# Earlier first weight loads, transfers of the first section in thirds of a unit, and new places for a recurrence woven into a mixture of experts

## What was changed

The first two weight loads (`w13`, 0 and 1) are issued from ScalarE's queue right behind the small constants, ahead of the token copies; the other weight loads, on SyncE's queue, wait until the second group of tokens has landed. The scatters and gathers of section 0, 24 each, no longer go in bursts of four at the start of a unit: transfer i waits for the end of the down products of an earlier unit where i % 3 is 0, and for the end of the up products where i % 3 is 2. They are spread so over 8 units in place of 6. The routed sum's four transposes get a gap between them, in which pieces of the recurrence can stand. All places in the three tables and the steps that transfers wait for are new, and there are 18 drain units in place of 10.

```diff
-N_DRAIN = 10
+N_DRAIN = 18
...
             for q in range(NXT):
                 load_x(q)
+            sp.wait_ge(s_x[1], 16)
             for n in range(N_ACT_LOADS, NSTAGE):
                 load_weight(n)
...
+            def third(first, i):
+
+                if i % 3 == 0:
+                    pool.wait_ge(s_down, first + i // 3 - DOWN_LAG)
+                elif i % 3 == 2:
+                    pool.wait_ge(s_up, first + i // 3 + 1)
...
                 for k in range(TOPK):
+                    if n == 0:
+                        third(SCATTER_AT[0][0], j * TOPK + k)
                     after_step(SCATTER_STEP, n, j, k)
...
                 for k in range(TOPK):
+                    if n == 0:
+                        third(GATHER_AT[0][0], j * TOPK + k)
                     after_step(GATHER_STEP, n, j, k)
...
-                                if not paced and u.i > 0 and n not in steps:
+                                if not paced and n > 0 and n not in steps:
                                     pool.wait_ge(s_up, min(u.i, N_UNITS))
...
+            for n in range(N_ACT_LOADS):
+                src, _, a, k, w = conv_parts(CONV[n])
+                act.dma_start(stage[:, n].rearrange("p (k w) -> p k w", k=k), src).then_inc(s_stage[n], 16)
...
             for q in range(NXT):
                 for i in range(2):
                     x_high(q, i)
-                src, _, a, k, w = conv_parts(CONV[q])
-                act.dma_start(stage[:, q].rearrange("p (k w) -> p k w", k=k), src).then_inc(s_stage[q], 16)
...
-            def sum_routed(q, kc):
+            def sum_routed(q, kc, gap):
 
                 for j in range(GROUP):
+                    if j > 0:
+                        gap()
```

Of the tables, TensorE's places around the last unit, 151 (everything from 152 on is drain):

```diff
 PE_AT = {
...
-    (151, 3): ((HIGH, 231),), (151, 5): ((STEP, 231),), (151, 11): ((HIGH, 232),), (151, 12): ((STEP, 232),),
-    (151, 19): ((HIGH, 233),), (152, 0): ((STEP, 233),), (152, 5): ((HIGH, 234),), (153, 0): ((STEP, 234),),
...
+    (151, 5): ((HIGH, 227),), (151, 7): ((STEP, 227),), (151, 14): ((HIGH, 228),), (151, 15): ((STEP, 228),),
+    (152, 5): ((HIGH, 229), (STEP, 229), (HIGH, 230), (STEP, 230), (HIGH, 231), (STEP, 231), (HIGH, 232), (STEP, 232),),
```

More of the change, by code:

```diff
@@ L118 @@
[L118 to L122, removed]
@@ new lines @@
+    (44, 2): ((FILL, 4), (FILL, 5), (HIGH, 8), (STEP, 8),), (44, 8): ((HIGH, 9),), (44, 9): ((STEP, 9),),
+    (44, 14): ((HIGH, 10), (STEP, 10),), (44, 15): ((HIGH, 11), (STEP, 11),), (45, 3): ((HIGH, 12),),
+    (45, 4): ((STEP, 12),), (45, 10): ((HIGH, 13),), (45, 11): ((STEP, 13),), (46, 3): ((HIGH, 14),),
+    (46, 4): ((STEP, 14),), (46, 11): ((HIGH, 15),),
+    (46, 12): ((STEP, 15), (FILL, 6), (FILL, 7), (HIGH, 16), (STEP, 16),), (47, 9): ((HIGH, 17),),
+    (47, 10): ((STEP, 17),), (48, 4): ((HIGH, 18),), (48, 5): ((STEP, 18),), (48, 11): ((HIGH, 19),),
@@ new lines @@
+    (48, 12): ((STEP, 19), (HIGH, 20),), (48, 13): ((STEP, 20),), (49, 6): ((HIGH, 21),), (49, 7): ((STEP, 21),),
+    (50, 1): ((HIGH, 22),), (50, 2): ((STEP, 22),), (50, 6): ((HIGH, 23), (STEP, 23),),
+    (50, 8): ((FILL, 8), (FILL, 9), (HIGH, 24), (STEP, 24),), (51, 2): ((HIGH, 25),), (51, 3): ((STEP, 25),),
+    (51, 10): ((HIGH, 26),), (51, 11): ((STEP, 26),), (51, 12): ((HIGH, 27),), (51, 13): ((STEP, 27),),
+    (52, 6): ((HIGH, 28),), (52, 7): ((STEP, 28),), (53, 1): ((HIGH, 29),), (53, 2): ((STEP, 29),),
@@ new lines @@
+    (67, 9): ((STEP, 53),), (67, 14): ((HIGH, 54), (STEP, 54),),
+    (67, 15): ((HIGH, 55), (STEP, 55), (FILL, 16), (FILL, 17), (HIGH, 56), (STEP, 56),), (69, 13): ((HIGH, 57),),
+    (70, 2): ((STEP, 57),), (70, 10): ((HIGH, 58),), (70, 11): ((STEP, 58),), (71, 3): ((HIGH, 59),),
+    (71, 4): ((STEP, 59),), (71, 11): ((HIGH, 60),), (71, 12): ((STEP, 60),), (72, 2): ((HIGH, 61), (STEP, 61),),
+    (72, 9): ((HIGH, 62),), (72, 10): ((STEP, 62),), (73, 4): ((HIGH, 63),), (73, 5): ((STEP, 63),),
@@ new lines @@
+    (73, 7): ((FILL, 18), (FILL, 19), (HIGH, 64), (STEP, 64),), (74, 4): ((HIGH, 65),), (74, 5): ((STEP, 65),),
+    (74, 8): ((HIGH, 66),), (74, 9): ((STEP, 66),), (75, 3): ((HIGH, 67),), (75, 4): ((STEP, 67),),
+    (75, 11): ((HIGH, 68),), (75, 12): ((STEP, 68),), (76, 6): ((HIGH, 69),), (76, 7): ((STEP, 69),),
+    (77, 2): ((HIGH, 70),), (77, 3): ((STEP, 70),), (77, 10): ((HIGH, 71),), (77, 11): ((STEP, 71),),
+    (78, 1): ((FILL, 20), (FILL, 21), (HIGH, 72), (STEP, 72),), (78, 7): ((HIGH, 73),), (78, 8): ((STEP, 73),),
@@ new lines @@
+    (103, 9): ((STEP, 127),), (103, 11): ((FILL, 34), (FILL, 35), (HIGH, 128), (STEP, 128),),
+    (103, 18): ((HIGH, 129),), (104, 1): ((STEP, 129),), (104, 7): ((HIGH, 130),), (104, 8): ((STEP, 130),),
+    (104, 18): ((HIGH, 131),), (104, 19): ((STEP, 131),), (105, 7): ((HIGH, 132),), (105, 8): ((STEP, 132),),
+    (105, 16): ((HIGH, 133),), (105, 17): ((STEP, 133),), (106, 4): ((HIGH, 134),), (106, 5): ((STEP, 134),),
+    (106, 16): ((HIGH, 135), (STEP, 135),), (106, 21): ((HIGH, 136),), (107, 1): ((STEP, 136),),
@@ new lines @@
+    (107, 10): ((HIGH, 137),), (107, 12): ((STEP, 137),), (107, 20): ((HIGH, 138),), (107, 21): ((STEP, 138),),
+    (108, 7): ((HIGH, 139), (FILL, 36), (FILL, 37), (STEP, 139),), (108, 14): ((HIGH, 140),),
+    (108, 15): ((STEP, 140),), (109, 5): ((HIGH, 141),), (109, 6): ((STEP, 141),),
+    (109, 14): ((HIGH, 142), (STEP, 142),),
+    (109, 15): ((HIGH, 143), (STEP, 143), (FILL, 38), (FILL, 39), (HIGH, 144), (STEP, 144),),
+    (110, 1): ((HIGH, 145),), (110, 2): ((STEP, 145),), (110, 7): ((HIGH, 146),), (110, 8): ((STEP, 146),),
@@ new lines @@
+    (110, 16): ((HIGH, 147),), (110, 17): ((STEP, 147),), (111, 4): ((HIGH, 148),), (111, 6): ((STEP, 148),),
+    (111, 13): ((HIGH, 149),), (111, 14): ((STEP, 149),), (112, 0): ((HIGH, 150),), (112, 1): ((STEP, 150),),
+    (112, 8): ((HIGH, 151),), (112, 9): ((STEP, 151),),
+    (112, 13): ((FILL, 40), (FILL, 41), (HIGH, 152), (STEP, 152),), (113, 4): ((HIGH, 153),),
+    (113, 5): ((STEP, 153),), (114, 3): ((HIGH, 154),), (114, 4): ((STEP, 154),), (114, 10): ((HIGH, 155),),
+    (114, 12): ((STEP, 155), (HIGH, 156),), (114, 13): ((STEP, 156),), (115, 4): ((HIGH, 157),),
@@ new lines @@
+    (120, 5): ((STEP, 167),), (120, 8): ((FILL, 44), (FILL, 45), (HIGH, 168), (STEP, 168),),
+    (120, 13): ((HIGH, 169),), (121, 1): ((STEP, 169),), (121, 7): ((HIGH, 170),), (121, 8): ((STEP, 170),),
+    (121, 12): ((HIGH, 171),), (121, 13): ((STEP, 171),), (122, 6): ((HIGH, 172), (STEP, 172),),
+    (122, 12): ((HIGH, 173),), (123, 1): ((STEP, 173),), (123, 7): ((HIGH, 174),), (123, 8): ((STEP, 174),),
+    (124, 2): ((HIGH, 175),), (124, 3): ((STEP, 175),), (124, 6): ((FILL, 46), (FILL, 47), (HIGH, 176), (STEP, 176),),
@@ new lines @@
+    (130, 6): ((HIGH, 187),), (130, 7): ((STEP, 187),), (130, 14): ((HIGH, 188),), (130, 15): ((STEP, 188),),
+    (131, 5): ((HIGH, 189),), (131, 7): ((STEP, 189),), (131, 17): ((HIGH, 190),), (131, 18): ((STEP, 190),),
+    (132, 7): ((HIGH, 191),), (132, 9): ((STEP, 191),),
+    (136, 3): ((FILL, 48), (FILL, 49), (FILL, 50), (FILL, 51), (HIGH, 192), (STEP, 192),), (136, 9): ((HIGH, 193),),
+    (136, 10): ((STEP, 193),), (136, 18): ((HIGH, 194),), (136, 19): ((STEP, 194),), (137, 6): ((HIGH, 195),),
@@ new lines @@
+    (137, 7): ((STEP, 195),), (137, 14): ((HIGH, 196),), (137, 16): ((STEP, 196),), (137, 22): ((HIGH, 197),),
+    (138, 1): ((STEP, 197),), (138, 7): ((HIGH, 198), (STEP, 198),), (138, 16): ((HIGH, 199),),
+    (138, 17): ((STEP, 199),), (139, 3): ((HIGH, 200), (FILL, 52), (FILL, 53), (STEP, 200),),
+    (139, 9): ((HIGH, 201),), (139, 10): ((STEP, 201),), (139, 12): ((HIGH, 202),), (139, 13): ((STEP, 202),),
+    (139, 19): ((HIGH, 203),), (140, 0): ((STEP, 203),), (140, 6): ((HIGH, 204),), (140, 7): ((STEP, 204),),
@@ new lines @@
+    (140, 18): ((HIGH, 205),), (140, 20): ((STEP, 205),), (141, 3): ((HIGH, 206),), (141, 4): ((STEP, 206),),
+    (141, 16): ((HIGH, 207),),
+    (141, 17): ((STEP, 207), (FILL, 54), (FILL, 55), (HIGH, 208), (STEP, 208), (HIGH, 209),),
+    (141, 21): ((STEP, 209),), (142, 8): ((HIGH, 210),), (142, 10): ((STEP, 210),), (142, 12): ((HIGH, 211),),
+    (142, 13): ((STEP, 211),), (143, 6): ((HIGH, 212),), (143, 7): ((STEP, 212),), (144, 1): ((HIGH, 213),),
+    (144, 2): ((STEP, 213),), (144, 9): ((HIGH, 214),), (144, 10): ((STEP, 214),), (145, 4): ((HIGH, 215),),
@@ new lines @@
+    (45, 7): ((GATE, 14), (STATE, 14), (Z, 4),), (46, 1): ((GATE, 15),), (46, 2): ((STATE, 15), (Z, 5), (GATE, 16),),
+    (46, 6): ((STATE, 16),), (46, 7): ((GATE, 17), (STATE, 17),), (47, 1): ((GATE, 18),), (47, 2): ((STATE, 18),),
+    (48, 1): ((GATE, 19),), (48, 2): ((STATE, 19), (GATE, 20),), (48, 6): ((STATE, 20),),
+    (48, 7): ((GATE, 21), (STATE, 21),), (49, 1): ((GATE, 22),), (49, 2): ((STATE, 22),),
+    (49, 7): ((GATE, 23), (STATE, 23), (GATE, 24), (STATE, 24),), (50, 2): ((GATE, 25),),
@@ new lines @@
+    (57, 2): ((GATE, 38), (STATE, 38), (GATE, 39), (STATE, 39), (GATE, 40),), (57, 3): ((STATE, 40),),
```

(136 more changed lines are left out.)

439 lines of the change are left out of this document (125 added, 314 removed), and 20 rows, old and new, of tables (GATHER_STEP, OUT_AT, SCATTER_STEP).

## The program it belongs to

```python
shared = silu(xf @ w1) * (xf @ w3) @ w2                    # hidden 512
s = sigmoid(concat([xf, tf], -1) @ router_W)
_, topk_idx = top_k(s + router_bias, 2)                     # gates: the chosen s, normalised
h = gelu(einsum('nc,ech->enh', xf, W1e), approximate=False) # hidden 256
y = einsum('enh,ehc->enc', h, W2e)
x = x + (shared + einsum('ne,enc->nc', combine, y)) / 3
def step(h, z_t):                                           # 256 steps, one after the other
    gate = sigmoid(h @ Wh.T + z_t @ Wz.T + b)
    return tanh(h * (1 - alpha) + gate * z_t)
out = x + scan(step, cond, x over time)
```

## Baseline

| what | value |
|---|---|
| median of three runs | 903.39 us |
| profiled execution, its time | 910.68 us |
| profiled execution, its span | 908.8 us |
| mean granted clock of TensorE | 0.914 |
| PE busy | 753.4 us (83%) |
| DVE busy | 558.3 us (61%) |
| ACT busy | 474.5 us (52%) |
| POOL busy | 265.8 us (29%) |

### Profiler output for the unedited kernel

How to read it: one execution, slowest core, us unless ns; L and a number is a source line. 1 busy time by engine, 2 the same in 40 slices (tenths; PEclk the granted TensorE clock), 3 DMA queues, 4 the chain that set the end, 5 groups by cost and what they waited for, 6 DMA issues and landing times.

```text
span 908.8 us, 23849 instructions
## 1 busy us (share of the span) xinstructions
PE 753.4 (83%) x8562; PEld 518.7 (57%) x8562; DVE 558.3 (61%) x2014; ACT 474.5 (52%) x1347; POOL 265.8 (29%) x284
## 2 busy tenths in 40 slices
PE   4978878749889887889878889897899998889753
PEld 3533567514768743678646777444688644576342
DVE  4865642308765567765657686776676566865744
ACT  4734544504557643556745566554666644566432
POOL 1056055053333045333045004555003055000200
PEclk8997989959989989999998999999999999999965
DMA  8732879562587563358768844345266227032100
GB/s 283 252 122 78 258 206 259 144 177 70 100 208 178 140 170 101 106 151 209 156 143 163 163 110 143 111 128 141 58 141 170 94 69 183 25 77 101 58 25 24
DMA packets 167106, 124.83 MB, mean 137 GB/s; under 512 B 119346, under 2 KB 147796, under 8 KB 166996
## 3 DMA queue, kind: packets, MB, share of 16 engines
q1 hardware_dynamic: 151076, 79.20, 36.3%
q0 software_dynamic: 14368, 41.96, 14.8%
q10 hardware_dynamic: 1552, 2.15, 0.7%
HBM read 39.90 MB, written 55.84 MB: 105 GB/s over the span
## 4 chain that ended last, share of the span: by engine, by line
PE 55%; DVE 18%; ACT 10%; issue 7%; DMA 6%; another core or an unknown queue 2%; SPq 2%; POOL 0%; DVEq 0%; ACTq 0%; POOLq 0%
PE bank L1682 52%; DMA xe<-x_slots_even 2%; DVE hid_low L1450 2%; DVE taken L1501 2%; DVE pre L1504 2%; ACT th L1198 2%; ACT hs_high L1206 2%; PE bank L1879 2%; DVE r_sum L1469 1%; DVE full L1443 1%; DVE r_part L1465 1%; PE bank L1814 1%; DVE zq L1483 1%; DMA y_got<-in_L_cond_w_dram 1%
## 5 line engine op out<-in xcount | busy, mean ns | idle before, releaser
L1682 PE MATMUL bank<-xe,w1e_high 128*128 128x128 f16 x1360 | 223.7, 225 | 9.6 <-issue 4.3
L1682 PE MATMUL bank<-xs,w_high 128*128 128x512 f16 x512 | 176.4, 395 | 14.4 <-DVE w_low L1620 6.2
L1682 PE MATMUL bank<-xe,w1e_low 128*128 128x128 f16 x680 | 149.8, 224 | 1.6 <-issue 1.5
L1198 ACT ACTIVATE th<-bank 128x64 f32<-128x64 f32 x256 | 56.8, 222 | 163.7 <-PE bank L1682 155.2
L1501 DVE SCALAR_TENSOR_TENSOR taken<-th,zq 128x64 f32<-128x64 f32 x256 | 58.3, 228 | 133.7 <-ACT th L1198 126.7
L1450 DVE TENSOR_TENSOR hid_low<-full,hid_high 128x512 f16<-128x512 f32 (+1 forms) x152 | 103.0, 678 | 52.3 <-ACT hid_high L1151 26.3
L1682 PEld LDWEIGHTS bank<-xe,w1e_high 128*128 x1360 | 119.4, 100 | 26.2 <-issue 14.5
L1682 PE MATMUL bank<-hs_high,gwt_high 128*128 128x32 f16 x1024 | 80.3, 180 | 50.0 <-ACT hs_high L1206 44.4
L1682 PEld LDWEIGHTS bank<-hs_high,gwt_high 128*128 128x128 f16 x1024 | 66.1, 99 | 94.0 <-ACT hs_high L1206 75.8
L1206 ACT ACTIVATE hs_high<-pre 128x64 f16<-128x64 f32 x256 | 65.3, 255 | 86.1 <-DVE pre L1504 72.1
L1682 PE MATMUL bank<-xs,w_low 128*128 128x512 f16 x256 | 101.1, 395 | 1.7 <-issue 1.6
(11 more groups left out here) (156 smaller groups left out, 1729.1 us busy)
## 6 DMA issues: line engine op xcount, KB each, us to landing
y_slots_even<-y_pair SPq DMA_DIRECT2D x45, 256.0 KB
y_slots_odd<-y_pair SPq DMA_DIRECT2D x37, 256.0 KB
x_res<-in_x_dram SPq DMA_DIRECT2D x16, 512.0 KB
out_dram<-o_tok SPq DMA_DIRECT2D x32, 256.0 KB
x_tok<-in_x_dram SPq DMA_DIRECT2D x14, 512.0 KB
x_slots_even<-zeros POOLq DMA_DIRECT2D x1, 4096.0 KB, 16.8
x_slots_odd<-zeros POOLq DMA_DIRECT2D x1, 4096.0 KB, 14.4
y_got<-in_L_cond_W1e_dram SPq DMA_DIRECT2D x4, 512.0 KB, 6.2
```

What stands on the lines that cost most here:

```text
L1198: nc.scalar.activation(flat3(th[:, s % 2]), gate_sums(s), ACT.Tanh, scale=0.5 / UP).then_inc(s_th, 1)
L1682: return pe.matmul(out_ap, w, mov, start=start, stop=stop, skip_group_check=True)
```

## Timing with the edit

The edit cost 0.6% of the run time.

| | before | after |
|---|---|---|
| median of 17 runs each, timed side by side | 903.97 us (897.28 to 910.86) | 908.73 us (903.05 to 920.31) |
| ratio to before, 95% interval | | 1.006 (1.0032 to 1.0087) |
| profiled execution: time, span | 910.68 us, 908.8 us | 908.82 us, 906.9 us |

The kernel became 0.6% slower. The time lies inside the predicted range, and the direction is wrong. The ratios in this text are taken over the fast runs alone and differ by up to 0.4% from the quotients of the medians beside them. The execution of before that was profiled took 6.7 us more than its median, so the two spans do not show the difference; what follows compares stages, and several traces of each stage.

The account below looks back on a forecast made before the run. TensorE was taken to set the pace almost everywhere, with idle time touched only at the start, section 0's transfers and the tail. The terms -3 - 8 + 2 + 3 = -6 us gave 898 us, range 888 to 909 us.

Parts of the forecast that it names:

- the new places as neutral: Across the rest of the kernel: the remaining new places, and the gaps in the routed sum, were taken to cost nothing.
- Thinner transfers give back a third of the idle time: Section 0's scatters and gathers: spreading them should return a third of 25 us of TensorE idle time, some 8 us.
- the earlier first weights: Start of the kernel: the first weight, issued near the start instead of at 5.47 us, lands earlier; gain 3 us.
- the late last scatter: Section 0: last scatter goes out at the end of unit 14, not in unit 12; takes back perhaps 2 us.
- The tail: After unit 151: steps 229 to 255 remain instead of 233 to 255; 7.3 us at most, 3 us counted.
- The prediction's way to the other side: Whole kernel: pacing gives nothing, late scatter and four steps cost fully, about 911 us; slower by over 0.5%: chance 0.20.

## Looking back

### Why the prediction was wrong

The main cause of the slowdown is GpSimd's gathers in sections 1 and 4, which lost their spacing: they now go out in unbroken rows, and beside such rows TensorE, ScalarE and VectorE come to a standstill together. The kernel with the early weights and section 0's new pacing alone, and every piece of the recurrence at its old place, took 0.9962 of the time before; dropping only those gathers' waits from it took it to 1.0162. Spacing the gathers again by thirds of a unit, with every piece at its new place, took the changed kernel from 1.006 to 0.9984. In the longest standstill, of 6.5 us, ScalarE and VectorE waited for semaphore increments of TensorE's that came 12.1 and 13.3 us after the recorded end of its instructions; why a row of gathers delays them stays open.

- **The prediction took the new places as neutral. This step failed.** The new places alone, without the early weights and without section 0's new pacing, made the kernel 1.0117 times as long (924.48 us against 911.15 us). The reason is not where the pieces of the recurrence stand. A gather is spaced by waiting for a step of the recurrence, and the gathers of section 1 can wait for no step past 47, since step 48 needs their own results. The new places run the steps ahead: in the traces step 47's gate is reached at 342.9 us, where with the old places and the same start and pacing it is at 350.6 us, while unit 60 starts later (339.1 against 335.1 us). So the steps named are past when the gathers come, and the last 8 of 24 name no step at all (2 before). In section 4, 17 of 24 name none (10 before), and step 191's gate is reached at 733.7 us against 740.3 us. The full diff shows the entries of -1 (no step) in those tables, and the prediction did not ask what had been spacing these transfers.

- **"Thinner transfers give back a third of the idle time" was right as a mechanism,** and it was applied to section 0 only. Beside section 0's gathers, units 32 to 40 took 58.3 us instead of 64.9. The same mechanism, run backwards in sections 1 and 4 by the same change, cost time there: units 56 to 64 took 64.9 us where the old places with the same start and pacing took 61.3, and units 128 to 136 took 48.2 instead of 43.1; a second trace of the same instructions showed 67.2 and 49.0 us. Counted from the traces as times over 0.8 us in which none of the three engines is busy, units 56 to 64 and 128 to 140 hold none in both traces of the kernel before, and 2.8 and 4.2 us after the change, 6.6 and 7.2 us with the new places alone, and 4.4 and 7.6 us with the old places and the dropped waits.

- **The prediction counted 3 us from the earlier first weights: the size was right, the gain was lost.** The first shared product came 3.3 us earlier (12.75 us instead of 16.05). Together with the thinner scatters unit 15 came 9.8 us earlier (93.2 us instead of 103.0). But the experts of section 0 wait for the last scatter and for the load behind it, and that load, 13.57 us long, ended at 106.20 us where it had ended at 106.55 us. TensorE waited 10.8 us at that point where it had waited 1.3 us. The prediction saw the late last scatter and priced it at 2 us; it took back all of the scatters' share and all of the start, some 9 us.

- **The tail was named and its size underrated, but it is not the cause.** The prediction counted 3 us for four more steps behind the last unit. From unit 151 to the last step the kernel took 59.3 us instead of 49.4, 9.9 us more, where 7.3 us was given as the most. Unit 151 came earlier by 11.9 us in return (840.4 us instead of 852.3), since fewer steps stand before it. With the old places put back from unit 136 on, the tail was 49.5 us again, and the kernel took 1.0109 of the time before, no less.

- **The prediction's way to the other side gave nearly the time (911 us) by luck.** It said that idle time belongs to each transfer and not to its burst, so that pacing gives nothing, while the late last scatter and the longer tail cost their full price. The late scatter and the tail did cost more than forecast, but its main reason is wrong: spacing the same gathers of section 1 took units 56 to 64 from 64.9 to 57.1 us.

- **What stays open.** The early weights and section 0's pacing alone gave 0.9962 of the time before, about 3.5 us. The lead of that kernel, 7.4 us at unit 64, had shrunk to 2.1 us at unit 151, and which wait took it back was not tested. Nor was a kernel tried in which section 4's gathers are really spaced with the new places: they run behind the units whose thirds should have spaced them. And the stages of the single traces do not add up to the measured loss: against that same kernel the whole change lost 5.9 us from unit 40 to 136 (533.2 against 527.3 us) and won the same back from there to the last step (137.2 against 143.1 us), so the size of the loss rests on the medians and ratios and not on these stages.

### What to carry to other kernels

Where a transfer's wait serves only to space it, its worth hangs on the wait ending late: work moved ahead of it removes the spacing without any line of the transfer being touched. So, when places are worked out anew, look at the issuing queue's starts in the trace after, and look for unbroken rows; pace such transfers by something that can't run ahead of them. And before pricing time won ahead of a load, follow the chain from that load back: if it hangs on the last transfer of a paced row, only that transfer's time counts.

### What the runs showed of the hardware

- Beside rows of indirect transfers launched by GpSimd without a break, one every 1.26 us, TensorE, ScalarE and VectorE came to a standstill together. In two traces with such rows, one with the old places put back from unit 136 on and one with the old places and the dropped waits, the standstills over 2 us beside the gathers of sections 1 and 4 began 4 to 17 us after the row's start, held for 2.6 to 6.5 us, and ended within 2.2 us of the row's end. In the first of them the last launch ended at 363.64 us, and ScalarE, TensorE and VectorE began again at 363.37, 364.02 and 366.30 us. The length of the row alone does not settle it: a row of 8 transfers over 10 us (351.31 to 361.45 us, with the early weights and section 0's pacing alone) caused no standstill, and one as long (352.2 to 362.6 us, with the waits dropped) caused one of 3.3 us.
- What ScalarE and VectorE wait for in such a standstill is TensorE. In the five traces with such rows there are 14 standstills over 1.5 us in units 56 to 64 and 128 to 140; each ends when an increment of a semaphore arrives that only TensorE raises, 3.6 to 12.1 us after the recorded end of TensorE's instruction (351.20 and 363.35 us in the longest one). Over each whole trace the median of that delay is 0.014 us. The same shows in the kernel before, beside the scatters of section 0: idle times of 15.6 us on VectorE and 15.5 us on ScalarE end with increments at 77.52 and 77.60 us, whose instructions are recorded as ended at 67.73 and 71.21 us; after the change the first of these came 0.04 us behind its instruction. The profile models the ends of matmuls, so whether the products themselves ended late or only the increments is not settled, nor how GpSimd's rows delay them. No packet of instructions moved on the DMA queues during the longest standstill.
- The Trainium skill says on its page "Trainium Architecture — The Big Picture", in the section on what this means for kernel authors, that among the engines only VectorE and GpSimd contend, for a shared port. That does not account for these rows: it is TensorE's increment that comes 12.1 us late in the longest standstill, and ScalarE's idle 9.59 us end with it.
- A scatter's row on GpSimd ends well before its data has landed: the last scatter of section 0 was on GpSimd from 88.20 to 89.89 us, and its transfer ran until 92.61 us. The Trainium skill says so on its page "Perfetto Trace Analysis", in the section on DMA instructions issued by GpSimd: the profiler's end is when the last descriptor has been written. The trace agrees, by 2.7 us here.
